# Graph attention layer: four buffers for the s/t compare, and packed words moved to another area

### What does this kernel compute?

```python
# x [8192, 128] f32, adj [8192, 8192] int32 (0 or 1), W [128, 128], a [256, 1]
Wh = x @ W
e = (Wh @ a1)[:, None] + (Wh @ a2)[None, :]      # s_i + t_j
e = where(e > 0, e, 0.2 * e)
e = where(adj > 0, e, -9e15)
h = elu(softmax(e, axis=1) @ Wh)
out = layernorm(x + h)                            # over the 128 features
```

### What does the change do?

The s/t compare has four buffers (IB) in place of two; they fill the whole of `x_sign`, so the packed words that lay in its second half go elsewhere. Two buffers of packed words (KB) serve slabs 0 to 19, and six others (KL), in the part of `shared` that held the projected x in the opening, serve slab 20 and all behind it.

```diff
-    KB = 6
+    KB = 2
+    KL = 6
...
-    IB = 2
+    IB = 4
...
+    FIRST_LONG = 20
...
-        x_ints = x_sign[:, :].bitcast(I32)
-        packed = [sb(f"packed{k}", [P, W8], I32)[:, :] for k in range(2)]
-        packed += [x_ints[:, IB * SLAB // 4 + k * W8:IB * SLAB // 4 + (k + 1) * W8] for k in range(KB - 2)]
+        packed = [sb(f"packed{k}", [P, W8], I32)[:, :] for k in range(KB)]
...
+        packed += [words[:, 2 * PB * W4 + (DB + k) * W8:2 * PB * W4 + (DB + k + 1) * W8] for k in range(KL)]
...
+        def pack_slot(n):
+            return n % KB if n < FIRST_LONG else KB + (n - FIRST_LONG) % KL
+
+        def pack_slot_used_by(n):
+            if n < FIRST_LONG:
+                return n - KB
+            return n - KL if n >= FIRST_LONG + KL else -1
...
             def pack(n):
                 dve.wait_ge(mask_ready, n + 1)
-                if n >= KB:
-                    wait_turned(dve, n - KB)
+                if pack_slot_used_by(n) >= 0:
+                    wait_turned(dve, pack_slot_used_by(n))
```

More of the change, by code:

```diff
@@ L68, in gat_kernel @@
         mask_ints = [m[:, :].bitcast(I32).rearrange("p (q w) -> p q w", q=2) for m in mask_bytes]
-        x_sign = sb("x_sign", [P, XR * GROUP], F32)
-        x_ints = x_sign[:, :].bitcast(I32)
         W8 = SLAB // 8
-        assert 4 * IB * SLAB // 16 + (KB - 2) * W8 <= XR * GROUP
-        packed = [sb(f"packed{k}", [P, W8], I32)[:, :] for k in range(2)]
-        packed += [x_ints[:, IB * SLAB // 4 + k * W8:IB * SLAB // 4 + (k + 1) * W8] for k in range(KB - 2)]
-        packed_words = [m.bitcast(F16) for m in packed]
+        packed = [sb(f"packed{k}", [P, W8], I32)[:, :] for k in range(KB)]
         values = sb("values", [P, NC * 4 * C1], F16)
@@ L109, in gat_kernel @@
         s_cols = [sb(f"s_cols{k}", [P, RB], F32) for k in range(2)]
+        x_sign = sb("x_sign", [P, XR * GROUP], F32)
+        assert IB * SLAB <= 4 * XR * GROUP
         x_nat = [x_sign[:, k * GROUP:(k + 1) * GROUP].rearrange("p (r d) -> p r d", r=RB) for k in range(XR)]
@@ L128, in gat_kernel @@
         first_words = scratch[:, :].bitcast(I32)
-        assert 2 * PB * W4 + DB * W8 <= NC * CW
+        assert 2 * PB * W4 + (DB + KL) * W8 <= NC * CW
+        packed += [words[:, 2 * PB * W4 + (DB + k) * W8:2 * PB * W4 + (DB + k + 1) * W8] for k in range(KL)]
         swung_words = [words[:, 2 * PB * W4 + k * W8:2 * PB * W4 + (k + 1) * W8] for k in range(DB)]
@@ L301, in _ @@
                         sp.wait_ge(pack_ready, n + 1)
-                        sp.dma_start_transpose(swung[slot], packed_words[n % KB]).then_inc(swung_landed[slot], 16)
+                        sp.dma_start_transpose(swung[slot], packed[pack_slot(n)].bitcast(F16)).then_inc(swung_landed[slot], 16)
             with sp.Else():
@@ L662, in pack @@
                 dve.wait_ge(mask_ready, n + 1)
-                if n >= KB:
-                    wait_turned(dve, n - KB)
+                if pack_slot_used_by(n) >= 0:
+                    wait_turned(dve, pack_slot_used_by(n))
                 low, high = mask_ints[n % MB][:, 0, :], mask_ints[n % MB][:, 1, :]
-                nc.vector.scalar_tensor_tensor(packed[n % KB], high, 1, low, ALU.logical_shift_left,
+                nc.vector.scalar_tensor_tensor(packed[pack_slot(n)], high, 1, low, ALU.logical_shift_left,
                                                ALU.bitwise_or).then_inc(pack_ready, 1)
@@ L936, in transposes @@
                     ins = nc.tensor.transpose(turned[(pe_turns(n) - 1) % TB][:, c, :],
-                                              packed_words[n % KB][:, c * P:(c + 1) * P],
+                                              packed[pack_slot(n)].bitcast(F16)[:, c * P:(c + 1) * P],
                                               ident_h[:, :])
```

### What did one profiled run look like?

The page is one execution under the profiler, slowest core; times in us unless marked ns, Lnnn a source line. Parts: engine busy times, 40 slices in busy tenths (PEclk is TensorE's granted clock), DMA queues, the critical chain, the costliest instruction groups (busy, mean ns, idle before and its releaser), DMA issues.

```text
span 1078.9 us, 32560 instructions
## 1 busy us (share of the span) xinstructions
PE 1025.2 (95%) x13251; PEld 965.3 (89%) x13251; DVE 820.7 (76%) x2273; ACT 900.6 (83%) x1078; POOL 179.6 (17%) x195
## 2 busy tenths in 40 slices
PE   8878889999999999999999999999999999999994
PEld 8868789999998999999999989999999999999993
DVE  4799977777877878786877777777777777687773
ACT  6779889888988888898988888898888889788831
POOL 0320012120212112021211212021211201121120
PEclk9989999999999999999999999999999999999997
DMA  5856789999999999999999999999999999999900
GB/s 150 275 181 228 251 282 377 298 305 298 299 287 315 297 259 336 310 283 318 303 294 321 261 316 307 297 296 296 302 268 333 289 313 318 295 264 319 261 22 22
DMA packets 226116, 297.89 MB, mean 276 GB/s; under 512 B 70192, under 2 KB 94896, under 8 KB 225968
## 3 DMA queue, kind: packets, MB, share of 16 engines
q10 hardware_dynamic: 154416, 272.73, 83.1%
q1 hardware_dynamic: 71552, 23.08, 11.2%
HBM read 276.89 MB, written 4.19 MB: 261 GB/s over the span
## 4 chain that ended last, share of the span: by engine, by line
PE 59%; ACT 4%; DMA 3%; issue 2%; DVE 2%; ACTq 1%; DVEq 0%; POOLq 0%; POOL 0%
PE acc L962 30%; PE acc L959 27%; DMA slabs<-in_adj_dram 3%; ACT x_sign L475 2%; PE psT L936 2%; ACTq L273 1%; ACT mask L441 1%; DVE shared L685 1%; ACT scratch L494 0%; DVE scratch L701 0%; ACT rest_part L494 0%; POOLq L53 0%; DVE scratch L809 0%; DVE scratch L817 0%; DVE scratch L832 0%
## 5 line engine op out<-in xcount | busy, mean ns | idle before, releaser
L962 PE MATMUL acc<-values,shared 128*128 128x129 f16 x7680 | 890.1, 222 | 0.0
L959 PE MATMUL acc<-values,shared 128*128 128x258 f16 x3840 | 888.4, 273 | 0.0
L962 PEld LDWEIGHTS acc<-values,shared 128*128 128x128 fp8e4 x7680 | 749.5, 98 | 50.7
L441 ACT ACTIVATE mask<-slabs 128x2048 uint8<-128x2048 int32 x256 | 486.0, 1900 | 34.9 <-DVE x_sign L666 20.5
L475 ACT ACTIVATE x_sign<-s_row,steep_t 128x512 uint8<-128x512 f32 x512 | 339.9, 711 | 98.5 <-DVE shared L685 84.3
L959 PEld LDWEIGHTS acc<-values,shared 128*128 128x128 fp8e4 x3840 | 377.6, 98 | 0.0
L672 DVE TENSOR_SCALAR x_sign<-s_row,neg_t 128x512 uint8<-128x512 f32 x512 | 271.0, 570 | 0.0
L685 DVE SCALAR_TENSOR_TENSOR shared<-psT,x_sign 128x256 int32<-128x256 int32 x256 | 96.9, 420 | 169.8 <-PE psT L936 168.1
L365 POOL TENSOR_TENSOR scratch<-mean_wh,empty 128x512 f32<-128x512 f32 x15 | 15.6, 1040 | 492.8 <-DVE rden L715 492.8
L693 DVE SCALAR_TENSOR_TENSOR shared<-psT,shared 128x256 int32<-128x256 int32 x256 | 95.5, 413 | 0.0
L685 DVE SCALAR_TENSOR_TENSOR shared<-shared,x_sign 128x256 int32<-128x256 int32 x224 | 86.7, 427 | 1.0
(11 more groups left out here) (96 smaller groups left out, 543.4 us busy)
## 6 DMA issues: line engine op xcount, KB each, us to landing
slabs<-in_adj_dram ACTq DMA_DIRECT2D x504, 512.0 KB, 7.0
x_sign<-in_x_dram SPq DMA_DIRECT2D x16, 256.0 KB, 2.9
slabs<-in_adj_dram SPq DMA_DIRECT2D x8, 512.0 KB, 7.9
scratch<-in_x_dram ACTq DMA_DIRECT2D x16, 256.0 KB, 8.6
out_dram<-scratch ACTq DMA_DIRECT2D x15, 256.0 KB, 7.3
shared<-x_sign SPq DMA_TRANSPOSE x75, 7.9
shared<-packed SPq DMA_TRANSPOSE x37, 7.4
out_dram<-scratch ACTq DMA_DIRECT2D x2, 128.0 KB, 1.9
```

Of the source, the lines that this page charges most:

```text
L441: nc.scalar.activation(mask[n % MB], slab[n % RING], ACT.Sign).then_inc(mask_ready, 1)
L959: mm(acc[r][:, 0:2 * C1], pos[:, at:at + P], values_of[:, 0:2, :], start=start, stop=False, skip_group_check=True)
L962: ins = mm(acc[r][:, 2 * C1:3 * C1], neg[:, at:at + P], values_of[:, k, :], start=False, stop=stop and k == 3, skip_group_check=True)
```

### What were the times without the change?

| | before |
|---|---|
| median of three runs | 1086.85 us |
| the profiled execution, and its span | 1080.76 us, 1078.9 us |
| TensorE matmuls busy | 1025.2 us, 95% of the span |
| ScalarE busy | 900.6 us, 83% |
| VectorE busy | 820.7 us, 76% |
| slab loads | 512 DMAs of 512 KB, 7 us from issue to landing |

### What happened to the run time?

The kernel now needs 0.7% less time.

The changed kernel takes 1078.41 us in the median of 11 runs (1074.61 to 1082.70), against 1086.71 us for the kernel before in the same comparison (11 runs, 1082.42 to 1089.94). The ratio is 0.993, with a 95% interval of 0.9911 to 0.995: some 7.6 us less, between 5.4 and 9.7.

The account below looks back on a forecast made before the run. The prediction took TensorE as the bound, busy 196 to 197 of every 200 us; 2 to 3 us at the first group change plus 2 us at 14 later ones, 4 to 5 off 1086.85, gave about 1082.5 us, range 1077 to 1087.5.

Parts of the forecast that it names:

- The first change gives 2 to 3 us: At the first group change ScalarE can arrive up to two slabs earlier, taking 2 to 3 us off TensorE's 4.3 us wait.
- The other 14 changes give 0.15 us each, 2 us in all: At 14 later group changes ScalarE's wait turns into one for the pack; evacuation comes about 0.15 us earlier, 2 us altogether.
- Moving the packed words costs zero: Packed words move to another place; their packs still wait for turns that are done in time, counted as zero.
- The way to a slower kernel by delayed packs: Packing into an area TensorE and VectorE read costs TensorE 0.3 us at 128 slab pairs: about 1120 us; slower, chance 0.06.

### Why was the prediction right, and where its sum was off?

The main cause of the gain is the first group change, where TensorE has to wait until ScalarE has evacuated the first group's sums and VectorE has combined them. With four buffers ScalarE's compares run two slabs further ahead of VectorE's splits, so it has fewer slabs left to work when the sums are complete, begins to evacuate them 4.21 us earlier, and TensorE waits 1.11 us in place of 4.27; the stretch at half clock that followed the long wait, worth 1.67 us, goes with it. With the lead of four buffers given up to slab 23 alone the kernel took 1077.19 us against 1082.98 and kept the whole gain (ratio 0.9937, interval 0.9913 to 0.996; the full change has 0.993, 0.9911 to 0.995); with it from slab 24 on alone it took 1083.31 us and kept none (1.0002, 0.9984 to 1.0019).

- *The first change gives 2 to 3 us.* Right in mechanism, a little small: 3.16 us of wait went. The step was that normalizations run only two slabs ahead there and need no pack that is still to come, so that ScalarE can arrive up to two slabs earlier. It does: its compare of slab 19, the last ahead of the evacuation, begins at 128.12 us in place of 133.92, though it still waits 1.42 us for a split, now that of slab 15. What is left, 1.11 us, is VectorE's: before, it was idle 3.07 us ahead of its first combine; after, ScalarE's first parts are ready, but VectorE begins the combine at 134.70 us, at once behind its last mask work of the slab before, without idle time.
- *The other 14 changes give 0.15 us each, 2 us in all.* The mechanism is shown, the size was wrong: 0.04 us each, 0.6 us in all. ScalarE's wait ahead of the compares did turn into one for the packs (ahead of the compares 94.8 us became 16.4, ahead of the normalizations 31.5 us became 103.3). The prediction took the end of a pack, 504.22 us, as the moment at which the normalization could begin instead of 504.37. It begins later than the end of the pack. At the like change of the kernel after the pack runs from 499.26 to 499.68 us by its duration, and the normalization begins at 499.77, 0.51 us behind the start of the pack; before it was 0.57 (504.37 less 503.80). The rows of the kernel after:

```profile
499.26 0.42 DVE L674 SCALAR_TENSOR_TENSOR shared<-mask 128x256 int32<-128x256 int32 x1
```

```profile
499.77 1.91 ACT L449 ACTIVATE mask<-slabs 128x2048 uint8<-128x2048 int32 x1 [1.16 <-DVE shared L674]
```

- *The sum left TensorE's clock out.* In the kernel before, the granted clock is 0.50, 1.2 GHz, from 139.1 to 142.5 us, 1 us behind the end of the 4.27 us of idle time; after the shorter wait it stays at 1.00. That is worth 1.67 us in the stretch to the next evacuation (62.31 in place of 63.98 us). With 56 surplus transposes in the wait, which left the evacuation late, the clock stayed at 1.00 and the stretch took 62.30 us: the idle time lowers the clock. The Trainium skill, "TensorE: Matmul & The Clock Gate", Part 1 (The HAM clock gate), says that idleness lets the clock gate fall back to half rate and that activity releases it; these traces agree, with 0.50 behind 4.27 us of idle time and 1.00 behind 1.11 us and behind the filled wait.
- *Moving the packed words costs zero.* Right: with the words moved and two buffers the ratio is 0.9994 (0.9978 to 1.0011). The way to a slower kernel by delayed packs didn't come about.
- *Sum.* Forecast 4 to 5 us, by 2 to 3 and 2; the traces give 3.16 + 1.67 + 0.6 = 5.4 us, and the runs 7.6 (5.4 to 9.7). So one term was too large by 1.4 us and a missing one of 1.7 us made up for it: that the sum comes so near to the traces' 5.4 us is luck, and the measured gain lies above it. The granted clock of every run gives a second account. By it the low clock (span times one less the mean granted clock, averaged over the runs, an estimate) takes 13.85 us in the kernel before and 11.11 us with the lead up to slab 23 alone; the rest of the span is 1068.16 and 1064.32 us. That is 2.7 us from the clock and 3.8 us from work and waits, with standard errors of 0.5 and 0.6, each somewhat above the trace's 1.7 and 3.2. Those traces are of single executions; whether the rest of about 2 us is chance or something that they don't show stays open.

### What carries over to other kernels?

A wait that is large in total can be worth little: of ScalarE's waiting ahead of its compares 78 us went and 72 us came back as waits for packs, and nearly all the gain came from one place where the engine's fixed program stood ahead of something that the bottleneck engine needed. Look for the longest single wait of the bottleneck engine in the part that the change acts on, and for what the engine that ends it does just before; the ramp at the start, where prefetch is still short, can have another limit than the steady state. When TensorE's idle time gets long enough for the granted clock behind it to fall, count the slow stretch as part of the price of the wait.

### What did the runs show of the hardware?

An idle wait of TensorE of 4.26 to 4.27 us was followed by 3.4 us at half clock (granted clock 0.50) in three kernels: the one before, the one with the words moved and two buffers, and the one with the lead from slab 24 on. The half clock began only after work had resumed, and not at a fixed time: 1.02 us behind it (138.08 and 139.10 us), 0.97 and 0.27 us. Waits of up to 2.62 us at later changes (that one in the kernel with the lead from slab 24 on) lowered nothing. Surplus transposes whose results were overwritten held the clock at 1.00 through 3.29 us of the same wait. A pack of 0.42 us on VectorE let ScalarE start 0.51 us after the pack's start.
